# Node layers: ScalarE converts 8 source tiles of a strip and VectorE 12, where it was 7 and 13

## The chip, the cores and the metric

The kernel runs on one core of a Trainium2 chip. The metric is device time in microseconds (us) for the whole program, from the runs of the kernel; a profile of one further execution shows where that time goes. The engines named below are TensorE (PE in the rows, its weight loads PEld), VectorE (DVE), ScalarE (ACT), GpSimd (POOL) and SyncE (SP, which here issues DMAs).

## The reference

A graph of 2,500 nodes with 256 features and 40,000 edges goes through four blocks, each added to its input: a relational graph layer pair, a mixture of 8 experts, three graph convolutions ("node layers"), and a second mixture of experts. The change touches the node layers alone. Each of them is

```python
def _gcn_layer(h_in, W, b, src, dst, norm, deg_inv, n):
    h = h_in @ W
    msg = h[src] * norm[:, None]
    agg = jax.ops.segment_sum(msg, dst, num_segments=n)
    return agg + h * deg_inv[:, None] + b
h = jax.nn.relu(_gcn_layer(x, W1, b1, src, dst, norm, deg_inv, n))
h = jax.nn.relu(_gcn_layer(h, W2, b2, src, dst, norm, deg_inv, n))
h = jax.nn.relu(_gcn_layer(h, W3, b3, src, dst, norm, deg_inv, n))
return h @ Wp + bp
```

with widths 256, 256 and 128.

## The kernel before

The nodes lie in 20 tiles of 128. Earlier in the program the edges have been counted into a dense table of 20 strips: strip b holds, for the 128 destination nodes of tile b, the number of edges from each of the 2,560 (padded) sources, as 16-bit floats, with a source's place in its tile (d) outside and the tile number (g) inside. So the sum over edges of a node layer is a dense product: for each destination tile b, TensorE multiplies 20 blocks of 128x128 counts, one for each source tile g, with the 20 tiles of node rows, and sums them in one PSUM bank.

TensorE wants the counts as 32-bit values with one block's 128 columns side by side. `node_layer` (line 1786) therefore converts each strip into one of two buffers `blocks`. The conversion is shared: ScalarE takes the first `OURS // P` source tiles in one instruction (`block_first`, lines 1872 to 1877), VectorE the rest in one instruction (`block_last`, lines 1920 to 1925):

```python
to = self.blocks[b % 2][:, OURS:NPAD].rearrange("p (g d) -> p g d", d=P)
v.tensor_copy(to, strip.rearrange("p (d g) -> p g d", g=TILES)[:, OURS // P:TILES, :]).then_inc(blocks_last, 1)
```

Both read every twentieth 16-bit element of the strip (a step of 40 bytes) and write a run of 32-bit values without gaps. With `OURS` at 7 tiles VectorE reads 13 groups of 128, starting 14 bytes into the strip, and writes one run of 1,664 values.

For destination tile b the orders on the engines are written out by hand:

- **TensorE** (lines 2019 to 2028): `dense(b)` for the first `OURS // P` blocks (line 1996, after a product with the identity at line 1990); `turn(b - 1)`, which transposes the finished row of the tile before (line 2006); `dense(b)` for the remaining blocks; `multiply(b - 1)`, the product with the layer's next weights (line 2015).
- **VectorE** (lines 1958 to 1970): `whole_row(b)` (1931), `next_low(b - 1)` (1955, in the last layer 1949 and 1951), `block_last(b + 2)` (1925), `turned_low(b)` (1940 twice or once, then 1943), and in the first two layers `low_piece` (1823).
- **ScalarE** (lines 1897 to 1910): `low_half(b)` (1883), `next_high(b - 1)` (1894, not in the last layer), `block_first(b + 2)` (1877), `turned_high(b)` (1890), `high_piece` (1818).
- **SyncE** (lines 1843 to 1854): once both conversions of strip b are done, the load of strip b + 3 into the same third of a three-fold buffer, then loads and stores of pieces of expert weights that are split on the way in the first two layers.

The waits between them: `multiply(b)` waits for line 1943 of `turned_low(b)`; line 1943 waits for ScalarE's line 1890, which waits for line 1940; `next_high(b)` and, in the last layer, line 1949 wait for `multiply(b)`; line 1955 waits for line 1894. `dense(b)` waits for both conversions of strip b. `block_first(b)` and `block_last(b)` wait until `dense(b - 2)` has read its buffer. Layer 0 makes 22 conversions on each of the two engines (two of them ahead of the first tile, two for the next layer), layer 1 makes 20 and layer 2 makes 18.

Of the kernel before, what the change touches and what calls it, by code (L numbers as in the profile page):

```python
# [17 lines left out]
P = 128  # L18
# [78 lines left out]
SPARE = 18  # L97
HOTS = 8
READ = 4
OURS = 7 * P  # L100
SPACING = 7
HIGHPIECE = 1
LOWPIECE = 4
# [55 lines left out]
class Program:  # L159
# [1626 lines left out]
    def node_layer(self, layer):  # L1786
# [14 lines left out]
        with self.stage_block() as (block, sem):  # L1801
# [69 lines left out]
            def _(act):  # L1871
                def block_first(b):
                    strip = self.strip_of(act, layer, b)
                    if b >= 2:
                        act.wait_ge(dense_full, b - 1)
                    to = self.blocks[b % 2][:, 0:OURS].rearrange("p (g d) -> p g d", d=P)
                    nc.scalar.activation(to, strip.rearrange("p (d g) -> p g d", g=TILES)[:, 0:OURS // P, :], ACT.Copy).then_inc(blocks_first, 1)  # L1877

# [38 lines left out]
            def _(dve):  # L1917
                v = nc.vector

                def block_last(b):  # L1920
                    strip = self.strip_of(dve, layer, b)
                    if b >= 2:
                        dve.wait_ge(dense_full, b - 1)
                    to = self.blocks[b % 2][:, OURS:NPAD].rearrange("p (g d) -> p g d", d=P)
                    v.tensor_copy(to, strip.rearrange("p (d g) -> p g d", g=TILES)[:, OURS // P:TILES, :]).then_inc(blocks_last, 1)

# [57 lines left out]
            def _(pe):  # L1984
                def dense(b, tiles):
                    to = psD[b % 2][:, 0:2 * width]
                    if tiles[0] == 0:
                        if b >= 2:
                            pe.wait_ge(rows_ready, b - 1)
                        nc.tensor.matmul(to, self.ident_high, self.node_tile(layer, b), start=True, stop=False)  # L1990
                        if b >= begin:
                            pe.wait_ge(blocks_first, b + 1 - begin)
                    elif b >= begin:
                        pe.wait_ge(blocks_last, b + 1 - begin)
                    for g in tiles:
                        last = nc.tensor.matmul(to, self.blocks[b % 2][:, g * P:(g + 1) * P], self.node_tile(layer, g),  # L1996
                                                start=False, stop=(g == TILES - 1))
                    if tiles[-1] == TILES - 1:
                        last.then_inc(dense_full, 1)

                def turn(b):
                    pe.wait_ge(rows_ready, b + 1)
                    if b >= 2:
                        pe.wait_ge(whole_ready, chunks * (b - 1))
                    for k in range(chunks):
                        last = nc.tensor.transpose(psT[b % 2][:, k * P:(k + 1) * P], self.hn[b % 2][:, k * P:(k + 1) * P], self.ident[:, :])
                    last.then_inc(rows_turned, 1)
# [11 lines left out]
                with self.when(pe, True):  # L2019
                    for b in range(TILES):  # L2020
                        dense(b, range(0, OURS // P))
                        if b:
                            turn(b - 1)
                        dense(b, range(OURS // P, TILES))
                        if b:
# [477 lines left out]
```

## Time and profile before

| | us |
|---|---|
| median of 3 runs | 2181.36 |
| lowest and highest run | 2176.98, 2187.7 |
| the profiled execution, its own time | 2178.18 |
| span of the profiled execution, first to last instruction | 2176.4 |
| node layer 0 in the span | about 1341 to 1487 |
| node layer 1 | about 1487 to 1627 |
| node layer 2 | about 1627 to 1747 |

The three node layers are some 406 us of the 2176.4. The profile gives busy times by engine, the idle time before each group of instructions and what ended it, and a timeline of single instructions; the time from the profiled execution's first to its last instruction is 1.8 us below its own time. Nothing outside of the node layers reads `OURS`.

### The profile page before, as it was taken

The numbers are of one execution on the slowest core, as the hardware profiler recorded it, in microseconds if no ns is written. First come the engines' busy times: TensorE is split into PE (matmuls) and PEld (weight loads), VectorE is DVE, ScalarE is ACT, GpSimd is POOL, SyncE is SP. The second block draws the span as 40 slices with busy tenths as digits, with TensorE's granted clock in tenths as the row PEclk, the third lists the DMA queues.
The fourth block names the chain that finished last, engine by engine and source line by source line (L and its number), as shares of the span: only waits on it lengthen the run. The fifth ranks groups of instructions, "written<-read, shape, count | busy, mean of one in ns | idle before, by whom it ended". The sixth has DMA issues, their size and how long they took to land. (4 is left out here: it accounts for less than half of the span.)

```text
span 2176.4 us, 35354 instructions
## 1 busy us (share of the span) xinstructions
PE 1824.8 (84%) x10587; PEld 1572.8 (72%) x10587; DVE 1437.2 (66%) x3415; ACT 801.7 (37%) x1856; POOL 886.1 (41%) x860
## 2 busy tenths in 40 slices
PE   3899999968989999469999957997976645999997
PEld 3787777857878888458888846775766644888886
DVE  5677666626766666356666657886877855777774
ACT  4444343333444343003333325554544320333332
POOL 5777777737777777013343312000000001333332
PEclk9899999978999899769999978998998955999998
DMA  5899888867888888474624233664653276224262
GB/s 188 289 299 309 284 298 298 292 225 242 273 291 291 284 283 279 178 299 129 213 47 131 40 87 120 216 222 163 232 202 121 84 275 262 59 41 130 43 207 31
DMA packets 212735, 432.82 MB, mean 199 GB/s; under 512 B 25780, under 2 KB 123936, under 8 KB 208416
## 3 DMA queue, kind: packets, MB, share of 16 engines
q1 hardware_dynamic: 161848, 320.83, 40.8%
q0 software_dynamic: 48096, 106.74, 20.0%
q10 hardware_dynamic: 2568, 2.56, 0.4%
q8 instruction: 105, 1.72, 0.3%
q14 instruction: 118, 0.97, 0.1%
HBM read 256.77 MB, written 113.77 MB: 170 GB/s over the span
## 5 line engine op out<-in xcount | busy, mean ns | idle before, releaser
L1510 PEld LDWEIGHTS ps<-slots,rows 128*128 128x128 f32 x2504 | 372.4, 209 | 142.8 <-issue 63.7
L1510 PE MATMUL ps<-slots,rows 128*128 128x96 f32 x2504 | 399.1, 292 | 86.0 <-DMA rows<-tab_h,gidx_node 29.4
L1378 DVE TENSOR_TENSOR sums<-sums,ps 128x192 f32 x626 | 219.8, 351 | 254.4 <-PE ps L1510 228.4
L1542 PE MATMUL ps<-fixed,sums 128*128 128x256 f32 x1280 | 370.5, 413 | 2.3 <-DVE sums L1383 2.3
L1189 POOL DMA_INDIRECT rows<-tab_h,gidx_node x311 | 305.5, 982 | 100.4 <-issue 89.3
L1189 POOL DMA_INDIRECT rows<-tab_x,gidx_node x305 | 298.8, 980 | 95.7 <-issue 86.2
L2335 PE MATMUL ps<-ring,halves 128*128 x1128 | 289.6, 406 | 7.2 <-DVE halves L2402 3.6
L2366 PE MATMUL ps<-ring,halves 128*128 x752 | 282.6, 410 | 4.0 <-DVE halves L2407 4.0
L2451 ACT ACTIVATE x_all<-ps 128x512 f32<-128x512 f32 x188 | 113.2, 602 | 456.4 <-PE ps L2354 456.4
L1996 PE MATMUL ps<-node_rows,blocks 128*128 128x512 f32 (+1 forms) x1200 | 267.2, 376 | 0.8 <-ACT blocks L1877 0.8
L1542 PEld LDWEIGHTS ps<-fixed,sums 128*128 128x128 f32 x1280 | 235.8, 206 | 21.9 <-DVE sums L1383 2.6
L2335 PEld LDWEIGHTS ps<-ring,halves 128*128 128x128 f32 x1128 | 209.1, 192 | 50.5 <-issue 8.4
L1996 PEld LDWEIGHTS ps<-node_rows,blocks 128*128 128x128 f32 x1200 | 211.5, 204 | 32.0 <-ACT blocks L1877 1.3
L2096 POOL IOTA x_all<- 128x20 f32 x2 | 0.3, 148 | 494.9 <-POOLq L232 494.9
L2407 DVE TENSOR_TENSOR halves<-x_all,halves 128x512 fp32r<-128x512 f32 x188 | 130.1, 692 | 104.5 <-ACT halves L2452 104.5
L1313 ACT ACTIVATE slots<-iota,dst_in_bucket 128x96 f32<-128x96 f32 x626 | 181.1, 360 | 27.5 <-PEq L232 26.7
L2365 PE MATMUL ps<-ring,halves 128*128 x658 | 185.7, 282 | 0.0
L2366 PEld LDWEIGHTS ps<-ring,halves 128*128 128x128 f32 x752 | 142.4, 189 | 31.1 <-issue 4.4
L2312 POOL DMA_INDIRECT out<-x_all,place_of_slot x47 | 74.4, 1583 | 196.6 <-ACT x_all L2459 164.0
L2312 POOL DMA_INDIRECT x_sum<-x_all,place_of_slot x47 | 74.5, 1585 | 189.5 <-ACT x_all L2459 166.6
L2304 POOL DMA_INDIRECT x_all<-tab_node,token_of_slot x94 | 93.1, 991 | 122.0 <-POOLq L232 80.3
L2417 DVE TENSOR_TENSOR whole<-ps,acc 128x512 f32<-128x512 f32 x188 | 121.1, 686 | 31.8 <-PE ps L2335 24.6
(252 smaller groups left out, 2818.5 us busy)
## 6 DMA issues: line engine op xcount, KB each, us to landing
ring<-split_weights SPq DMA_DIRECT2D x16, 4096.0 KB, 14.8
split_weights<-fixed SPq DMA_DIRECT2D x176, 256.0 KB
sums<-fixed SPq DMA_DIRECT2D x80, 560.0 KB, 5.2
slots<-tab_counts SPq DMA_DIRECT2D x40, 640.0 KB, 4.1
fixed<-in_ffn_units SPq DMA_DIRECT2D x88, 256.0 KB, 3.9
split_weights<-weight_pieces SPq DMA_DIRECT2D x80, 256.0 KB, 2.5
fixed<-fixed SPq DMA_DIRECT2D x19, 700.0 KB, 5.8
tab_counts<-fixed SPq DMA_DIRECT2D x20, 640.0 KB, 5.0
```

Source lines behind the costliest of these rows:

```text
L1189: nc.gpsimd.indirect_dma_start(rows[:, s * D:(s + 1) * D], None, table, bass.IndirectOffsetOnAxis(ap=gidx[:, t:t + 1], axis=0)).then_inc(g ...
L1313: last = nc.scalar.activation(to[:, j * SLOTW:(j + 1) * SLOTW], self.iota[:, 0:SLOTW], ACT.Square, scale=-1.0, bias=self.rel[:, t:t + 1])
L1378: v.tensor_tensor(to, to, sums_bank(t).rearrange("p (s w) -> p s w", w=WIN), ALU.add).then_inc(added, 1)
L1510: last = t_.matmul(sums_bank(t)[:, k * SLOTW:(k + 1) * SLOTW], rows[:, s * D + k * P:s * D + (k + 1) * P], self.onehots[:, h * SLOTW:(h + ...
L1542: last = t_.matmul(to, lhs, weights[:, at:at + D], start=(n == 0), stop=(n == PRODUCTS - 1))
L1996: last = nc.tensor.matmul(to, self.blocks[b % 2][:, g * P:(g + 1) * P], self.node_tile(layer, g), start=False, stop=(g == TILES - 1))
L2312: nc.gpsimd.indirect_dma_start(to, bass.IndirectOffsetOnAxis(ap=self.place[:, i:i + 1], axis=0), yout[i % 2], None, compute_op=ALU.add).th ...
L2335: ins = nc.tensor.matmul(to, lhs[left], weights(slot, right, at, n), start=first and (left, right) == (0, 0), stop=last and left == 1)
L2365: nc.tensor.matmul(psY[i % 2][:, 0:D], hT_low[:, c * P:(c + 1) * P], weights(slot, 0, at, D), start=False, stop=False)
L2366: last = nc.tensor.matmul(psY[i % 2][:, 0:2 * D], hT_high[:, c * P:(c + 1) * P], both_halves(slot, at, D), start=(c == 0), stop=(c == HC - 1))
L2407: nc.vector.tensor_tensor(hT_low[:, b * 512:(b + 1) * 512], hT[:, b * 512:(b + 1) * 512], hT_high[:, b * 512:(b + 1) * 512], ALU.subtract) ...
L2417: last = nc.vector.tensor_tensor(h[:, b * 512:(b + 1) * 512], psH[b][:, :], bias(e, b * 512, 512), ALU.add)
```

## The change

One constant, which both conversions, the place of `turn(b - 1)` among TensorE's products and the start of VectorE's read are computed from:

```diff
--- before.py
+++ after.py
@@ -97,7 +97,7 @@
 SPARE = 18
 HOTS = 8
 READ = 4
-OURS = 7 * P
+OURS = 8 * P
 SPACING = 7
 HIGHPIECE = 1
 LOWPIECE = 4
```

After it, ScalarE's instruction at line 1877 converts 8 groups of 128 (1,024 elements a partition) and VectorE's at line 1925 converts 12 (1,536 elements), starting 16 bytes into the strip and writing one run of 1,536 values. TensorE transposes the row of the tile before after 8 blocks of 20 in place of 7. The number of instructions, the semaphores, the DMAs and the buffers stay as they are.

## Rows read from the trace of the kernel before

**Rows 1.** Windows, layers 0 to 2: busy PE, PEld, DVE, ACT, POOL; PEclk, DMA share, GB/s.
```profile
1341.00:1487.00 146.00, 124.99 (x580) 97.82 (x580) 120.00 (x142) 74.67 (x102) 0.00 (x0) 0.96 0.58 199
1487.00:1627.00 140.00, 123.29 (x580) 96.80 (x580) 111.14 (x140) 69.27 (x100) 0.00 (x0) 0.95 0.60 207
1627.00:1747.00 120.00, 77.06 (x500) 72.53 (x500) 90.03 (x118) 43.27 (x58) 0.00 (x0) 0.86 0.29 95
```

**Rows 2.** Waits of TensorE in layers 0, 1, 2: us in total, times, longest us.
```profile
PE ps L2015 <- DVE turned L1943: 11.9, 19, 0.7
...
PE ps L2015 <- DVE turned L1943: 6.9, 19, 0.7
...
PE ps L2015 <- DVE turned L1943: 36.9, 19, 2.4
```

**Rows 3.** Timeline, layer 0, one period: start, duration, instruction, [idle before, its end].
```profile
1363.20 0.98 PE L2015 MATMUL ps<-node_weights,turned 128*128 128x256 f32 x6 [0.62 <-DVE turned L1943]
...
1364.22 0.48 ACT L1894 ACTIVATE node_rows<-ps,dinv 128x256 fp32r<-128x256 f32 x1 [0.65 <-PE ps L2015]
...
1364.59 1.88 ACT L1877 ACTIVATE blocks<-slots 128x896 fp32r<-128x896 f16 x1
...
1364.73 0.48 DVE L1955 SCALAR_TENSOR_TENSOR node_rows<-ps,dinv,node_rows 128x256 fp32r<-128x256 f32 x1 [0.41 <-ACT node_rows L1894]
...
1365.13 3.27 DVE L1925 CAST blocks<-slots 128x1664 fp32r<-128x1664 f16 x1
...
1368.30 0.60 DVE L1940 TENSOR_SCALAR hT<-ps,scratch 128x128 f32<-128x128 f32 x2
...
1368.94 0.42 ACT L1890 ACTIVATE turned<-hT 128x256 fp32r<-128x256 f32 x1 [2.47 <-DVE hT L1940]
...
1369.39 0.42 DVE L1943 TENSOR_TENSOR turned<-hT,turned 128x256 fp32r<-128x256 f32 x1 [0.48 <-ACT turned L1890]
...
1369.87 0.98 PE L2015 MATMUL ps<-node_weights,turned 128*128 128x256 f32 x6 [0.62 <-DVE turned L1943]
```

**Rows 4.** Timeline, the end of layer 0.
```profile
1478.59 3.08 DVE L1925 CAST blocks<-slots 128x1664 fp32r<-128x1664 f16 x1
...
1483.15 1.65 PE L2015 MATMUL ps<-node_weights,turned 128*128 128x256 f32 x6 [4.86 <-DVE turned L1943]
```

**Rows 5.** Timeline, layer 2: products after long and short waits, one at the lower clock.
```profile
1652.19 0.62 PE L2015 MATMUL ps<-node_weights,turned 128*128 128x256 f32 x3 [1.48 <-DVE turned L1943]
...
1653.64 3.17 DVE L1925 CAST blocks<-slots 128x1664 fp32r<-128x1664 f16 x1
...
1657.80 0.63 PE L2015 MATMUL ps<-node_weights,turned 128*128 128x256 f32 x3 [2.38 <-DVE turned L1943]
...
1674.65 0.62 PE L2015 MATMUL ps<-node_weights,turned 128*128 128x256 f32 x3 [0.88 <-DVE turned L1943]
...
1680.26 1.01 PE L2015 MATMUL ps<-node_weights,turned 128*128 128x256 f32 x3 [2.38 <-DVE turned L1943]
```

**Rows 6.** Groups of instructions by shape: busy us, mean ns, idle before.
```profile
L1925 DVE CAST blocks<-slots 128x1664 fp32r<-128x1664 f16 x40 | 129.2, 3233 | 4.9 <-PEq L232 4.9
...
L2400 DVE CAST halves<-ps 128x256 fp32r<-128x256 f32 x47 | 19.4, 414 | 8.7 <-PE ps L2330 8.7
...
L2400 DVE CAST halves<-x_all 128x256 fp32r<-128x256 f32 x47 | 14.2, 301 | 1.6
...
L771 DVE CAST ident_high<-ident 128x128 fp32r<-128x128 f32 x1 | 0.2, 227 | 9.8 <-PEq L232 9.8
...
L1877 ACT ACTIVATE blocks<-slots 128x896 fp32r<-128x896 f16 x40 | 75.1, 1879 | 2.8 <-PEq L232 2.8
...
L1890 ACT ACTIVATE turned<-hT 128x256 fp32r<-128x256 f32 x40 | 16.7, 417 | 95.8 <-DVE hT L1940 95.8
...
L1890 ACT ACTIVATE turned<-hT 128x128 fp32r<-128x128 f32 x20 | 6.2, 309 | 63.5 <-DVE hT L1940 63.5
```

**Rows 7.** Timeline, the first products of layer 0.
```profile
1343.61 7.22 PE L1996 MATMUL ps<-node_rows,blocks 128*128 128x512 f32 x20 [0.82 <-ACT blocks L1877]
```

## The prediction

> **What bounds the kernel now.** Only the three node layers read the changed constant, so I look first at their windows [rows 1]. TensorE is busy for 125 of 146 us in layer 0, 123 of 140 in layer 1, and 77 of 120 in layer 2; VectorE for 120, 111 and 90. Two engines are nearly full in the first two layers, so busy time alone doesn't say which of them sets the pace. The waits do [rows 2]: TensorE stops at line 2015, its product with the next weights, 19 times in each layer, always for VectorE's line 1943, for 11.9, 6.9 and 36.9 us. It stops nowhere else but at the starts and ends of layers.
>
> The timeline of one period shows what stands behind that wait [rows 3]. The product starts at 1363.20 and takes 0.98; ScalarE's line 1894 follows at 1364.22, VectorE's 1955 at 1364.73, **VectorE's conversion (line 1925) at 1365.13 for 3.27**, then line 1940 twice (0.60), ScalarE's 1890 (0.42), VectorE's 1943 (0.42), and the next product starts at 1369.87. Each step begins where the one before it ends: it is a closed loop of 6.67 us, and the conversion is half of it. TensorE's own work in the period is 6.67 less the wait of 0.62, so 6.05. In layer 1 the loop is the same with narrower products, and the mean wait is 6.9 / 19 = 0.36. In layer 2 the period is 5.61 (from 1652.19 to 1657.80), with a wait of up to 2.38 [rows 5]. ScalarE's conversion is not in the loop: it ends at 1366.47, and ScalarE then idles 2.47 before line 1890 [rows 3].
>
> **What the change does to the two conversions.** The number of instructions, waits and DMAs stays; two lengths, a start address and the place of one transpose change.
>
> ScalarE, line 1877: the price of an element comes from the group of 896 elements at 1,879 ns, and the fixed part from line 1890, 309 ns for 128 elements and 417 for 256, so 0.84 ns an element and some 200 fixed [rows 6]. (1879 - 200) / 896 = 1.87 ns an element of strided read; 1,024 elements make 2.12 us, 0.24 more. It hides in the 2.47 us of idle time ahead of line 1890. Without that cover it would cost 0.24 at each of 60 conversions, 14 us. One place has no cover: the first conversion of layer 0, for which TensorE waits [rows 7]: 0.24 us lost once.
>
> VectorE, line 1925: the trace has no such instruction with 12 groups, so I bound it. The fixed part: conversions from SBUF to SBUF take 227 ns for 128 elements and 301 for 256 [rows 6], 0.58 ns an element and 153 fixed. The strided one now costs (3233 - 153) / 1664 = 1.85 ns an element. **Upper bound**, the same price an element: 153 + 1536 x 1.85 = 3.00 us, 0.24 less than now. **Middle**, two elements in the time of one: 153 + 768 x 1.85 = 1.57 us, 1.66 less. **Lower bound**, the dense rate: 153 + 1536 x 0.58 = 1.04 us. Above the upper bound there is a rival, below.
>
> I take the middle, for two reasons from rows. First, VectorE has a faster way that this instruction doesn't use: 256 elements from SBUF cost 301 ns, from PSUM 414, thus (414 - 153) / 256 = 1.02 ns an element against 0.58 [rows 6]. Second, the strided read costs VectorE and ScalarE the same for an element, 1.85 and 1.87 ns, though their dense rates differ (0.58 and 0.84): VectorE now fetches one element at a time, as ScalarE does, and the access sets the price. What changes in the instruction is the start (14 to 16 bytes) and the count: 13 groups, written as a run of 1,664, can't be cut into two halves of whole groups, 12 groups and a run of 1,536 can. The rows with the faster rate have even counts [rows 6].
>
> Beside that, the Trainium skill (Vector Engine (DVE) Microarchitecture Reference, section 5.1) states that a one-source instruction between SBUF operands takes two elements a cycle through both read ports, if the outermost counts of source and destination are both even, or odd and equal. By it 13 against 1,664 falls out now, and 12 against 1,536 falls in. The same section says that four-byte alignment makes no difference, which speaks against the reason in the change's title, but not against its effect. No run so far shows either.
>
> **The sum** at 1.57 us, against the profiled execution (2178.18):
> - Layer 0: the loop would be 6.67 - 1.66 = 5.01, below TensorE's own 6.05. So TensorE becomes what is late next, and the gain is the waits that vanish: 11.9 [rows 2].
> - The end of layer 0: behind the last dense product the last conversion stands in the open, 3.08 us of TensorE's wait of 4.86 [rows 4]. At (3080 - 153) / 1664 = 1.76 ns for each of 768 steps it takes 1.50: 1.6 less.
> - Layer 1: 6.9 [rows 2], and its end as in layer 0: 1.6.
> - Layer 2: 18 conversions. The mean saving at 3.17 us [rows 5] is 3.17 - 153 ns - 768 x 1.81 ns = 1.63. Of the 18 products behind them 12 now wait longer than that (2.15 to 2.38), and 6 wait 0.88 to 1.48, together 7.3; [rows 5] has two of each. These six stand behind stretches in which TensorE ran slower: a product takes 1.01 there for 0.62 [rows 5], and the mean granted clock of the stage is 0.86 of full speed [rows 1]. So 12 x 1.63 + 7.3 = 26.9.
> - The start: -0.24.
>
> Together 48.7 us. The transpose at line 2006 comes one dense product later, and VectorE's line 1940 needs it behind the conversion. In layer 0, counted from the start of line 2015's product: TensorE's 6.05 less 0.98 for that product, over 20 blocks, the identity and two transposes, is 0.22 each; identity, 8 blocks and both transposes end at 0.98 + 11 x 0.22 = 3.4. The conversion starts at 1.93 (1365.13 against 1363.20 [rows 3]) and would end at 3.5; line 1943 would end 1.4 later, at 4.9, against 6.05, so half a microsecond of delay has room too. So it costs nothing. SyncE's strip loads start earlier with the conversions, and the DMA share of 0.6 [rows 1] leaves room.
>
> The profiled execution is 3.2 us below the median of the three runs. I take the gain from the median, 2181.4 - 48.7 = **2132.7 us**, 2.2% less.
>
> **Rivals.**
> 1. *Only the twelfth part is saved*: the strided instruction keeps its price an element (neither the start nor the count matters). Layers 0 and 1: 20 x 0.24 each, below the waits of 0.62 and 0.36 a period; layer 2: 18 x 0.23; less 0.24 at the start. 4.8 + 4.8 + 4.1 - 0.2 = 13.5 us: 2167.9. For it: the trace has no strided instruction at the faster rate. Against it: the price of one access on both engines.
> 2. *A rate between*, as the two halves hinder each other: at 2.3 us the conversion still frees TensorE in layers 0 and 1 (0.93 saved, more than 0.62 and 0.36), so only layer 2 and the ends shrink: 11.9 + 6.9 + 2 x 0.8 + 18 x 0.9 - 0.2 = 36.4: 2145. The upper bound for this is rival 1.
> 3. *Slower*: the two halves are read 12 bytes apart in the same strip and meet in the memory at each step. That decides from a step of (3233 - 153) / 768 = 4.0 ns, more than twice the access of 1.85. With three accesses' time a step it is 153 + 768 x 5.55 = 4.4 us, 1.2 above now, for 58 conversions in loops: 70 us, 2251. Against it: ScalarE reads the same strip in the same time as VectorE now, [rows 3], and without dense products beside it the conversion falls from 3.27 only to 3.08 [rows 3, 4], so other readers cost 6%.
> 4. *ScalarE becomes the bound*: it would need its conversion to end behind VectorE's line 1940. It starts 0.54 ahead of VectorE's [rows 3] and lasts 2.12, so it ends 1.58 behind VectorE's start, where VectorE's own ends at 1.57 and line 1940 0.6 later. Costs nothing unless VectorE gets under 1 us.
>
> **How the numbers follow.** Chances: forecast (1.4 to 1.9 us) 0.66; rival 2 0.09; rival 1 0.18; rival 3 0.03; the dense rate in part, with TensorE's clock back at full in layer 2, 0.04. That last: if TensorE keeps the granted clock of layer 0 (0.96 [rows 1]) in layer 2, the six short waits would take the whole saving (2.5 us), the three products of 1.01 would shrink (1.2), and the dense rate would bring up to 0.5 a period (9): up to 13 us more, 2120. The forecast's own range is 2124 to 2140, with some 4 us for the spread of the runs. The range that holds 8 of 10 must take in rival 2 and rival 1 and ends at 2118 and 2171. A difference of about 0.5% (11 us) is what a measurement of this kernel can tell from none. The forecast and rival 2 lie far beyond it, rival 1 (0.62%) near it: two thirds of it count as faster, a third as the same. Faster 0.88, same 0.08, slower 0.04.
>
> **What would show it.** In the changed kernel's profile: line 1925 with 128x1536 at 1.5 to 1.7 us (3.0 speaks for rival 1, above 3.2 for rival 3); TensorE's waits at line 2015 near zero in layers 0 and 1, and about 10 us in layer 2; line 1877 at 2.12; periods of 6.05 us in layer 0 and 4.0 in layer 2; the three layers in some 358 us instead of 406. The prediction is wrong if line 1925 stays above 2.6 us, or if TensorE's waits go to another line (2006, for the later transpose, or 1996, for ScalarE) as the waits at 2015 go.

## The result, and the profile after

The changed kernel takes 2115.76 us (median of 4 runs, 2113.93 to 2118.68) against 2181.3 before (4 runs): a ratio of 0.9698, 95% interval 0.9671 to 0.9726, or 65.5 us less. The forecast was 2132.7, 48.7 us less, with a range from 2118 to 2171: the sign is right, but the forecast gain is a quarter too small, and the median lies 2.2 us below the low end of the range. The profiled execution has a span of 2112.2 us against 2176.4.

The groups of the two conversions in the changed kernel (busy us, mean ns of one, idle before) answer to [rows 6]:

```profile
L1925 DVE CAST blocks<-slots 128x1536 fp32r<-128x1536 f16 x40 | 65.2, 1633 | 4.9 <-PEq L232 4.9
...
L1877 ACT ACTIVATE blocks<-slots 128x1024 fp32r<-128x1024 f16 x40 | 85.8, 2147 | 2.8 <-PEq L232 2.8
```

VectorE's conversion went from 3,233 to 1,633 ns (forecast 1.57 us), ScalarE's from 1,879 to 2,147 (forecast 2.12). (1633 - 153) / 768 is 1.93 ns for a step of two elements, against 1.85 for a single one before.

TensorE's waits for VectorE at line 2015 in layers 0, 1 and 2 (us in total, times, longest), against 11.9, 6.9 and 36.9 in [rows 2], of which the first two leave out the layer's end:

```profile
PE ps L2015 <- DVE turned L1943: 3.1, 1, 3.1
...
PE ps L2015 <- DVE turned L1943: 2.8, 1, 2.8
...
PE ps L2015 <- DVE turned L1943: 16.3, 19, 1.4
```

In layers 0 and 1 the one wait that is left is the end of the layer; the 19 others are gone. In layer 2 there are still 19, of 16.3 us together.

The windows of the three layers (busy PE, PEld, DVE, ACT, POOL, then granted clock, DMA share, GB/s), against [rows 1]:

```profile
1341.00:1469.00 128.00, 119.45 (x580) 98.92 (x580) 86.00 (x142) 82.92 (x102) 0.00 (x0) 0.96 0.66 226
1469.00:1595.00 126.00, 117.30 (x580) 97.50 (x580) 82.32 (x140) 77.16 (x100) 0.00 (x0) 0.96 0.67 230
1595.00:1684.00 89.00, 66.57 (x500) 62.33 (x500) 62.19 (x118) 47.82 (x58) 0.00 (x0) 0.96 0.39 128
```

The layers fill windows of 128, 126 and 89 us where they filled 146, 140 and 120. In layer 2 the mean granted clock rose from 0.86 to 0.96 of full speed.

The timeline of one period of layer 0, as [rows 3], and the product at the layer's end, as [rows 4]:

```profile
1362.13 0.88 PE L2015 MATMUL ps<-node_weights,turned 128*128 128x256 f32 x6
...
1363.04 0.48 ACT L1894 ACTIVATE node_rows<-ps,dinv 128x256 fp32r<-128x256 f32 x1 [0.24 <-PE ps L2015]
...
1363.41 2.16 ACT L1877 ACTIVATE blocks<-slots 128x1024 fp32r<-128x1024 f16 x1
...
1363.55 0.48 DVE L1955 SCALAR_TENSOR_TENSOR node_rows<-ps,dinv,node_rows 128x256 fp32r<-128x256 f32 x1 [0.23 <-ACT node_rows L1894]
...
1363.95 1.63 DVE L1925 CAST blocks<-slots 128x1536 fp32r<-128x1536 f16 x1
...
1365.06 3.02 PE L1996 MATMUL ps<-node_rows,blocks 128*128 128x512 f32 x12
...
1365.50 0.60 DVE L1940 TENSOR_SCALAR hT<-ps,scratch 128x128 f32<-128x128 f32 x2
...
1366.13 0.42 ACT L1890 ACTIVATE turned<-hT 128x256 fp32r<-128x256 f32 x1 [0.56 <-DVE hT L1940]
...
1366.59 0.42 DVE L1943 TENSOR_TENSOR turned<-hT,turned 128x256 fp32r<-128x256 f32 x1 [0.48 <-ACT turned L1890]
...
1367.91 0.88 PE L2015 MATMUL ps<-node_weights,turned 128*128 128x256 f32 x6
...
1465.21 1.27 PE L2015 MATMUL ps<-node_weights,turned 128*128 128x256 f32 x6 [3.13 <-DVE turned L1943]
```

The period is 5.78 us (1362.13 to 1367.91) where it was 6.67. Line 1943 ends at 1367.01, 0.9 us ahead of the product that needs it; the product has no wait. ScalarE's idle time ahead of line 1890 shrank from 2.47 to 0.56 and still covers its longer conversion. At the layer's end the wait of 4.86 is 3.13.

Two products and a conversion in layer 2, as [rows 5]:

```profile
1614.35 0.62 PE L2015 MATMUL ps<-node_weights,turned 128*128 128x256 f32 x3 [0.85 <-DVE turned L1943]
...
1615.80 1.64 DVE L1925 CAST blocks<-slots 128x1536 fp32r<-128x1536 f16 x1
...
1618.42 0.62 PE L2015 MATMUL ps<-node_weights,turned 128*128 128x256 f32 x3 [0.84 <-DVE turned L1943]
```

The period is 4.07 us (forecast 4.0) where it was 5.61, and it is the same 4.04 to 4.10 in all 17 periods; the three of some 6.0 us with slow products are gone.

### The profile page after: what moved, and what is told of

It is laid out like the page before. It is cut to its first block and busy times, and to the rows that moved or that the text cites. A ratio compares the mean times of both kernels' runs of the same rounds, so it can differ in the third digit from the quotient of the medians.

```text
span 2112.2 us, 35354 instructions
## 1 busy us (share of the span) xinstructions
PE 1792.6 (85%) x10587; PEld 1557.8 (74%) x10587; DVE 1347.4 (64%) x3415; ACT 822.8 (39%) x1856; POOL 889.4 (42%) x860
## 5 line engine op out<-in xcount | busy, mean ns | idle before, releaser
L1542 PE MATMUL ps<-fixed,sums 128*128 128x256 f32 x1280 | 363.9, 407 | 1.8 <-DVE sums L1383 1.8
L1189 POOL DMA_INDIRECT rows<-tab_x,gidx_node x305 | 303.4, 995 | 95.8 <-issue 86.9
L1996 PE MATMUL ps<-node_rows,blocks 128*128 128x512 f32 (+1 forms) x1200 | 258.0, 366 | 1.3 <-ACT blocks L1877 1.3
L1996 PEld LDWEIGHTS ps<-node_rows,blocks 128*128 128x128 f32 x1200 | 202.5, 194 | 32.2 <-ACT blocks L1877 1.6
## 6 DMA issues: line engine op xcount, KB each, us to landing
ring<-split_weights SPq DMA_DIRECT2D x16, 4096.0 KB, 14.7
```

The lines of the kernel that those rows point to most:

```text
L1189: nc.gpsimd.indirect_dma_start(rows[:, s * D:(s + 1) * D], None, table, bass.IndirectOffsetOnAxis(ap=gidx[:, t:t + 1], axis=0)).then_inc(g ...
L1542: last = t_.matmul(to, lhs, weights[:, at:at + D], start=(n == 0), stop=(n == PRODUCTS - 1))
```

## What was open

Two theories of the cause, each with a prediction of its own: **count**, that VectorE takes two elements a step if the outermost counts of what it reads and of what it writes fit each other, so that 12 groups against a run of 1,536 do and 13 against 1,664 don't; and **start**, the reason that the change was first given (the prediction speaks of it as the change's title; the heading of this document leaves it out), that the read must begin on a four-byte word. In the changed kernel both hold at once; since the strip has 20 tiles, any split by this constant starts on a four-byte word exactly when its count is even. Open too was where the other 17 us of the gain come from.

## Experiments on the cause

The edits below are shortened to what matters. Line numbers in the variants are a few higher than in the kernel before. Each ratio is to the kernel before on the same chip: a median of 2182.22 us beside the next four variants, 2181.99 beside the four after them; each variant ran 2 to 8 times.

**Twelve groups from byte 14.** The changed kernel, with VectorE on tiles 7 to 18 (TensorE multiplies ScalarE's eight blocks first, as before):

```diff
-    nc.scalar.activation(to, by_tile[:, 0:8, :], ACT.Copy).then_inc(blocks_first, 1)
+    nc.scalar.activation(to, by_tile[:, 0:7, :], ACT.Copy)
+    nc.scalar.activation(to_19, by_tile[:, 19:20, :], ACT.Copy).then_inc(blocks_first, 1)
-    v.tensor_copy(to, by_tile[:, 8:20, :]).then_inc(blocks_last, 1)
+    v.tensor_copy(to, by_tile[:, 7:19, :]).then_inc(blocks_last, 1)
```

> The changed kernel, but VectorE converts 12 groups that start 14 bytes into the strip (tiles 7 to 18), not on a four-byte word; ScalarE converts tiles 0 to 6 and, in a second instruction, tile 19; TensorE multiplies the eight blocks of ScalarE first. Theory 'count' (the number of groups being even, as the run of 1,536 is, gives two elements a step): the VectorE conversion takes 1.64 us as in the changed kernel, and the time stays near 2116 us. Rival 'start' (the four-byte start gives it, as the change's title says): the conversion takes 153 ns + 1536 x 1.85 ns = 3.0 us, and the time is near 2168.

Measured: 2119.9 us, ratio to the kernel before 0.9718 (0.9672 to 0.9764). The group of VectorE's conversion:

```profile
L1928 DVE CAST blocks<-slots 128x1536 fp32r<-128x1536 f16 x40 | 65.2, 1632 | 4.9 <-PEq L232 4.9
```

1,632 ns, as from byte 16: the four-byte start isn't needed. The periods of the three layers are 5.78, 5.73 and 4.07 as in the changed kernel.

**Thirteen groups from byte 12.** The kernel before, with VectorE on tiles 6 to 18 (`by_tile[:, 6:19, :]`) and ScalarE on tiles 0 to 5 and 19.

> The kernel before, but VectorE's 13 groups start 12 bytes into the strip (tiles 6 to 18), on a four-byte word; ScalarE converts tiles 0 to 5 and, in a second instruction, tile 19. Theory 'count': 13 groups against a run of 1,664 stay at 3.27 us, the time near 2181. Rival 'start': 153 ns + 832 x 1.93 ns = 1.76 us, and the time is near 2120. A third, that both are needed: 3.0 in the run with 12 groups from 14 bytes, 3.27 here.

Measured: 2181.26 us, ratio 1.0008 (0.9989 to 1.0027).

```profile
L1928 DVE CAST blocks<-slots 128x1664 fp32r<-128x1664 f16 x40 | 129.2, 3234 | 4.9 <-PEq L232 4.9
```

3,234 ns: the four-byte start isn't enough either. It is neither a condition, as the run before shows, nor does it help by itself: the theory "start" falls.

**Thirteen groups into thirteen rows.** The kernel before with its split and its start at byte 14; only what VectorE writes has four unused columns behind each block, and TensorE reads the blocks at their new places:

```diff
-    to = self.blocks[b % 2][:, OURS:NPAD].rearrange("p (g d) -> p g d", d=P)
+    to = self.blocks[b % 2][:, OURS:].rearrange("p (g d) -> p g d", d=P + 4)[:, :, 0:P]
```

> The kernel before with its 7 and 13 groups and its start at 14 bytes; only VectorE's destination differs: its 13 blocks are written with 4 unused columns behind each, so that the written pattern has 13 rows of 128 as the read one has, and not one run of 1,664. Theory 'count' in the form that the Trainium skill gives it (outermost counts both even, or odd and equal): 153 ns + 832 x 1.93 ns = 1.76 us, periods of 5.78 and 5.73 us in layers 0 and 1 and 4.2 in layer 2, time near 2119. Rival 'start', and the form that only an even count will do: 3.27 us and 2181.

Measured: 2122.64 us, ratio 0.973 (0.9683 to 0.9778).

```profile
L1926 DVE CAST blocks<-slots 128x1664 fp32r<-128x1664 f16 x40 | 74.3, 1859 | 4.9 <-PEq L233 4.9
```

1,859 ns for the same 1,664 elements that took 3,233. So neither the number of groups nor the place of the read was what kept the kernel before slow, but that the written blocks lay without gaps and so made one run of 1,664, an even count beside 13. With 13 rows on both sides VectorE takes two elements a step. This is the rule of the Trainium skill (Vector Engine (DVE) Microarchitecture Reference, section 5.1: both even, or odd and equal), and here the runs agree with it in all three forms: even on both sides (from byte 14 too), odd against even, odd and equal. The same section says that the first port takes the larger half of an odd count; 7 groups of 128 are 896 steps, and (1859 - 153) / 896 is 1.90 ns, near the 1.93 of the 12 groups, where 832 steps would make 2.05. That agrees, but nothing else here tests it. The periods of the three layers are 5.82, 5.78 and 4.29 us, 0.04 to 0.09 longer than expected; why the first two are longer than in the changed kernel was not tried.

**Eleven groups and one.** The changed kernel with VectorE's 12 groups in two instructions, so that only the lengths change:

```diff
-    v.tensor_copy(to, by_tile[:, 8:20, :]).then_inc(blocks_last, 1)
+    v.tensor_copy(to_8_18, by_tile[:, 8:19, :])
+    v.tensor_copy(to_19, by_tile[:, 19:20, :]).then_inc(blocks_last, 1)
```

> The changed kernel, but VectorE's 12 groups are converted by two instructions, of 11 groups and of 1, so that the long one has an odd count against a run of 1,408: what the change's lengths alone are worth. Theory 'loop' with 'count': 153 ns + 1408 x 1.85 ns = 2.76 us and some 0.28 for the one group, 3.0 in all; periods 0.23 to 0.27 shorter than before: 6.4 us in layer 0, 6.1 in layer 1, 5.4 in layer 2; time near 2168. For the part of the gain that was not forecast, theory 'stop' (a stop of TensorE costs 0.25 us beyond the wait, however short the wait is): period less wait stays at 6.05 and 5.98 as before, so that layer 1 waits only about 0.12 and still has a period of 6.1. Rival (the cost shrinks with the wait): period less wait comes closer to 5.78 and 5.73.

Measured: 2162.39 us, ratio 0.9911 (0.9882 to 0.994), 19.8 us less than before. The two groups:

```profile
L1926 DVE CAST blocks<-slots 128x1408 fp32r<-128x1408 f16 x40 | 111.0, 2775 | 4.9 <-PEq L232 4.9
...
L1928 DVE CAST blocks<-slots 128x128 fp32r<-128x128 f16 x40 | 10.9, 272 | 0.0
```

2.775 and 0.272 us, and (2775 - 153) / 1408 is 1.86 ns an element in the long one: one at a time. The two together are 0.19 shorter than the single one before; the period of layer 0 shrinks by 0.26. The lengths alone are worth three tenths of the change's gain; rival 1 had put them at 13.5 us. The timeline shows the products at line 2015 (line 2018 in this kernel), two of layer 0, two of layer 1, the last with what stands ahead of it and with its weight load (PEld), and one of layer 2:

```profile
1389.80 0.98 PE L2018 MATMUL ps<-node_weights,turned 128*128 128x256 f32 x6 [0.36 <-DVE turned L1946]
...
1396.22 0.98 PE L2018 MATMUL ps<-node_weights,turned 128*128 128x256 f32 x6 [0.38 <-DVE turned L1946]
...
1510.57 0.89 PE L2018 MATMUL ps<-node_weights,turned 128*128 128x128 f32 x6
...
1513.58 3.00 PE L1999 MATMUL ps<-node_rows,blocks 128*128 128x512 f32 x12
...
1516.15 0.42 DVE L1946 TENSOR_TENSOR turned<-hT,turned 128x256 fp32r<-128x256 f32 x1 [0.48 <-ACT turned L1890]
...
1516.63 0.74 PEld L2018 LDWEIGHTS ps<-node_weights,turned 128*128 128x128 f32 x6 [0.48 <-DVE turned L1946]
1516.63 0.89 PE L2018 MATMUL ps<-node_weights,turned 128*128 128x128 f32 x6
...
1662.55 0.62 PE L2018 MATMUL ps<-node_weights,turned 128*128 128x256 f32 x3 [0.99 <-DVE turned L1946]
```

In layer 0 the period is 6.42, with a listed wait of 0.38: 6.04 of TensorE's own, as before. But in layer 1 the period is **6.06 and PE's rows list no wait**, while the changed kernel, with the same products, runs in 5.73. TensorE does wait for VectorE there: line 1946 ends at 1516.57, and the product starts 0.06 later. The record of the products ahead ends at 1516.58, so that only 0.05 us of idle time is left between the records, and it isn't listed; 0.33 us of each period are lost all the same. The product shows it too: 0.89 us for six, as behind a listed wait, against 0.78 when it follows without a stop. So the theory "stop" holds in that the unlisted part doesn't shrink with the wait.

The wait is not missing from the profile, though: the rows of the weight loads list it, 0.48 us above. The changed kernel's weight loads at line 2015 list none in the full periods of layers 0 and 1. The lists of the weight loads in the kernel before, over the full periods of layers 0 and 1, against the 11.9 and 6.9 of [rows 2]:

```profile
PEld ps L2015 <- DVE turned L1943: 19.9, 19, 1.1
...
PEld ps L2015 <- DVE turned L1943: 14.9, 19, 1.1
```

Neither list is the loss. By the starts of the products the change saved 16.9 us in the 19 periods of layer 0 and 11.7 in those of layer 1, between what the two lists say.

Where the unlisted part hides is to be seen beside the period of the changed kernel above. There the 12 blocks of line 1996 start at 1365.06 and their record lasts 3.02, to 1368.08; the next product starts at 1367.91, 0.17 before that. Products follow each other every 0.24 us while each record is 0.39 long. The same row in the kernel before, in the period of [rows 3]:

```profile
1366.01 3.24 PE L1996 MATMUL ps<-node_rows,blocks 128*128 128x512 f32 x13
```

It ends at 1369.25, and the wait of 0.62 is counted from there. TensorE could have gone on some 0.16 earlier. Another 0.10 is in the product: 0.98 behind a wait, 0.88 without. Together they make the 0.27 of 6.67 - 0.62 - 5.78.

## Experiments on what is late next

**Ten and ten.** One more step of the constant (`OURS = 10 * P`).

> The changed kernel with one more step of the same constant: 10 tiles for ScalarE, 10 for VectorE. By the measured step of 1.93 ns VectorE's conversion takes 153 ns + 640 x 1.93 ns = 1.39 us, 0.25 less, ScalarE's 200 ns + 1280 x 1.9 ns = 2.6 us. Theory (layers 0 and 1 are TensorE's, layer 2 is still the loop through VectorE's conversion): periods stay 5.78 and 5.73; in layer 2 4.07 becomes 3.82; 18 x 0.25 + 2 x 0.25 at the layers' ends - 0.5 at the start = 4.5 us less than the changed kernel. Rival (ScalarE's longer conversion is now late, ahead of its line 1890 in layers 0 and 1 or 2): periods grow, the time stays or rises.

Measured: 2113.41 us, ratio 0.968 (0.9659 to 0.9701). The two conversions, and two products of layer 2:

```profile
L1925 DVE CAST blocks<-slots 128x1280 fp32r<-128x1280 f16 x40 | 55.6, 1391 | 4.8 <-PEq L232 4.8
...
L1877 ACT ACTIVATE blocks<-slots 128x1280 fp32r<-128x1280 f16 x40 | 105.2, 2631 | 2.8 <-PEq L232 2.8
...
1634.88 0.62 PE L2015 MATMUL ps<-node_weights,turned 128*128 128x256 f32 x3 [0.61 <-DVE turned L1943]
...
1638.69 0.63 PE L2015 MATMUL ps<-node_weights,turned 128*128 128x256 f32 x3 [0.59 <-DVE turned L1943]
```

The period of layer 2 is 3.81 to 3.85, as expected; layer 0 stays at 5.78, layer 1 at 5.76. The gain over the changed kernel on the same chip (2117.66, below) is 4.2 us, against 4.5 expected; the intervals of the two ratios overlap, so the periods carry this reading, not the total.

**The bias row later.** The changed kernel; in the last layer line 1951 stands behind `turned_low(b)`:

```diff
     turned_low(b)
     if b < pieces:
         low_piece(dve, b)
+    if b and final:
+        add_bias(b - 1)
```

> The changed kernel; in the last layer VectorE adds the bias row (line 1951, 0.43 us) not ahead of the conversion but behind line 1943, where it idles 0.40 us for TensorE's product. Theory (layer 2 is a loop in which each step of VectorE between the product and line 1943 counts): period 4.07 less 0.38 = 3.7, 18 x 0.38 = 6.8 us less than the changed kernel. Rival (TensorE is as good as full in layer 2, since a part of its stop isn't listed as a wait): period less than 0.2 shorter, under 4 us.

Measured: 2111.3 us, ratio 0.9677 (0.9657 to 0.9697), 6.4 us below the changed kernel; these two intervals overlap as well, and the periods decide. Two products of layer 2:

```profile
1632.09 0.62 PE L2022 MATMUL ps<-node_weights,turned 128*128 128x256 f32 x3 [0.40 <-DVE turned L1943]
...
1635.70 0.62 PE L2022 MATMUL ps<-node_weights,turned 128*128 128x256 f32 x3 [0.39 <-DVE turned L1943]
```

A period of 3.61, with a wait of 0.39: layer 2 is still the loop through VectorE, and 0.43 us of work moved into its idle time shortens it by 0.46.

**Both, in the last layer alone** (`ours = 10 * P if final else OURS`, and the later bias row).

> The changed kernel; in the last layer alone both conversions take 10 tiles, and the bias row is added behind line 1943. Theory: the two savings add up as long as TensorE isn't full: 4.07 - 0.25 - 0.38 = 3.44, against TensorE's own 4.07 - 0.84 listed - 0.25 unlisted = 3.0; 18 x 0.63 = 11.3 us less than the changed kernel, near 2104. Rival (TensorE or ScalarE becomes the bound of layer 2 on the way): period 3.6 or more.

Measured: 2105.63 us, ratio 0.9657 (0.9633 to 0.9682), 76 us below the kernel before and 12.0 below the changed kernel on the same chip: it beats both. One period of layer 2:

```profile
1619.52 0.62 PE L2023 MATMUL ps<-node_weights,turned 128*128 128x256 f32 x3 [0.21 <-DVE turned L1944]
...
1620.18 0.42 DVE L1950 TENSOR_TENSOR x_all<-x_all,ps 128x256 f32<-128x256 f32 x1
...
1620.51 1.40 DVE L1926 CAST blocks<-strip 128x1280 fp32r<-128x1280 f16 x1
...
1622.54 0.29 DVE L1944 TENSOR_TENSOR turned<-hT,turned 128x128 fp32r<-128x128 f32 x1 [0.38 <-ACT turned L1891]
...
1622.89 0.41 PEld L2023 LDWEIGHTS ps<-node_weights,turned 128*128 128x128 f32 x3 [0.35 <-DVE turned L1944]
1622.89 0.62 PE L2023 MATMUL ps<-node_weights,turned 128*128 128x256 f32 x3
```

Its 17 periods last 3.36 to 3.44, as expected, and 7 of these products list no wait any more, as the last row. That doesn't make TensorE the bound: the weight load of that product lists 0.35. But ScalarE has come into the loop. Its waits for VectorE ahead of line 1890 (1891 here) over those 18 products, with the later bias row alone and with both:

```profile
ACT turned L1890 <- DVE hT L1940: 15.0, 18, 1.0
...
ACT turned L1891 <- DVE hT L1941: 0.3, 1, 0.3
```

ScalarE's conversion of 10 tiles takes 2.65 us in a period of 3.4, and the idle time that covered it is used up. The rival's condition, 3.6 us or more, did not come, but a further tile for ScalarE would be late here at once; that is an estimate from these rows and wasn't tried.

**The changed kernel again**, on the chip of these three.

> The changed kernel itself, beside the three variants on one chip: conversion 1.64 us, periods 5.78, 5.73 and 4.07, near 2116 us.

Measured: 2117.66 us (2116.86 to 2118.95), ratio 0.9704 (0.9685 to 0.9722); the conversion takes 1,632 ns and the periods are 5.78, 5.73 and 4.07.

## Why the prediction was off, step by step

The terms, from the starts of the products at line 2015 in both traces (us saved):

| | forecast | measured |
|---|---|---|
| layer 0, to its last full period, with the start | 11.7 | 16.3 |
| end of layer 0 | 1.6 | 1.7 |
| start and periods of layer 1 | 6.9 | 12.6 |
| end of layer 1 | 1.6 | 1.7 |
| layer 2, with its start | 26.9 | 31.1 |
| sum | 48.7 | 63.4 |

The spans differ by 64.2 us, so nearly all of the gain lies in these rows.

- **Right: what the change does to VectorE.** The fast way of VectorE, its price (1.63 us for 1.57), TensorE as the next bound in layers 0 and 1, the loop in layer 2 at 4.07 for 4.0, ScalarE's cover, the ends of layers, and that the later transpose costs nothing. The reason taken from rows, that 13 groups can't be halved, was wrong: written as 13 rows they run at the fast rate. What counts is that the counts fit on both sides.
- **Wrong: the step "TensorE's own work in the period is 6.67 less the wait of 0.62, so 6.05".** It is 5.78, and in layer 1 5.73 instead of 5.98. The list of waits starts a wait where the last product's record ends, and those records overlap when products follow each other, so each stop is longer than listed by some 0.27 and 0.25 us. With that the waits that vanish in layers 0 and 1, put at 11.9 and 6.9, were worth 16.9 and 11.7, and 9.8 of the 14.7 us by which the sum fell short are explained. Two readings of the same trace would have warned of it: the starts of products that follow each other without a stop, which give TensorE's own time, and the weight loads' list of waits, which is longer.
- **Too small: layer 2**, by 4.2 us. The six short waits were taken as fixed limits, though they stood behind spells of slow products. With the shorter loop there is no such spell (granted clock 0.96 for 0.86), and every period gained 1.5 or more, 29.0 in the first product's wait and the 17 periods where 26.9 was forecast. The forecast's sign shows the same: the waits fell only from 36.9 to 16.3 us, not to 10; the other 10.5 us are TensorE's busy time, 77.1 before and 66.6 after. Some 0.6 came at the layer's start (below), and 1.5 behind the last conversion, where nothing was forecast: before, the last blocks of the layer ran in a slow spell, as these rows show (before, then after).

```profile
1739.25 2.70 PE L1996 MATMUL ps<-node_rows,blocks 128*128 128x256 f32 x13
...
1676.98 1.67 PE L1996 MATMUL ps<-node_rows,blocks 128*128 128x256 f32 x12
```

The granted clock was 0.61 in the stretch from 1737.6 to 1742 before, and 1.00 from 1675.8 to 1678.5 after. The case with the clock back up was given 0.04 together with a dense rate that didn't come. In the run with 11 groups and 1, at a period of 5.34, spells remain (granted clock 0.86 in the layer; a wait of 0.99 in the row of 1662.55, between waits of 2.1). Why the clock stays up in the shorter loop wasn't tried.
- **Not forecast: parts of the starts of the layers.** Of the 1.7 us at the start of layer 1, 0.83 is the first period's wait, of which 0.67 was in the forecast; the rest is that the first 20 products ran faster (6.25 us in place of 6.92) and the product ahead of them too (1.27 for 1.65). Of the 2.1 at the start of layer 2, 1.55 is the first conversion's saving, which was forecast, and 0.6 is faster products ahead of it. The start of layer 0 cost 0.64 in place of 0.24, of which 0.25 are again the first 20 products. Those of layer 1 took 5.79 us in the second profile of the changed kernel and 6.96 in that with 13 rows on both sides, so this part changes from run to run and isn't the change's.
- **The range** was too short below, since the one term that all cases shared, TensorE's own time, had no bound of its own. The chances of "faster" add up to 0.91 by the prediction's own parts, not to 0.88; the time doesn't depend on that.

## What to carry to other kernels

Look at both sides of a VectorE conversion between SBUF operands: in these runs an odd count of groups written into a run without gaps lost the two-element rate (13 and 11 groups), and a few unused columns, or one group more or less, brought it back (13 padded, 12, 10); the start address made no difference. Before taking TensorE's own time as its period less its listed waits, check it against the spacing of its products' starts, and look at the weight loads' waits too: in overlapping records a stop is longer than it looks, and a loop can be late by 0.3 us a period with no wait among the products' rows.

## What was not expected of the hardware

A read with a step of 40 bytes costs VectorE hardly more for two elements at once than for one: 1.93 ns a step against 1.85. And a stop that cost TensorE 0.33 us in a period of 6.06 left no wait in the products' rows, only one of 0.48 in those of the weight loads.
